# Normalising x ahead of the wait for the feature constants, loading those constants ahead of the rotation tables, and 14 idle matmuls in front of the work

## The chip, the cores and the metric

One Trainium2 chip; the program runs on its 8 cores, one batch element of x to a core, with no traffic between cores. The time is that of the slowest core, in microseconds (us) on the device. A profiled execution gives a span for each core (first to last instruction) and a time of its own for the whole run.

## The reference, cut to what matters

Each core computes, for its 256 x 128 slice of x, two blocks, each with a layer norm before and after it and a residual:

```
x = x + layernorm(attn(layernorm(x)))     # A: linear attention, 16 heads of 8, 64 features a head
x = x + layernorm(ffn(layernorm(x)))      # B: two layers of windowed softmax attention (8 heads of 64) + gated GELU
```

The change touches the first microseconds of A:

```
qkv = layernorm(x) @ Wqkv + bqkv
q, k = q / |q|, k / |k|                                 # per head
feat = exp(clip(proj(q or k, omega) * sqrt(2 node) - node, -20, 20)) / sqrt(32) * sqrt(weight)
out = causal linear attention of feat(q), feat(k), v
```

`omega`, `node` and `weight` are the feature constants. With the biases of q, k and v, a block mask that sums squares over a head, and an owner mask, they are loaded as one pack of 128 rows, `feat_sb`.

## The kernel before, in words

The engines run five instruction streams written out by hand; each stream is in program order and streams meet only at semaphores. Nothing is planned or reordered by a program, so the order of the lines is the order on the engine.

The stages that matter here, each on both 128-row tiles of x:

1. **Loads.** SyncE issues x, `feat_sb` (170 KB), `attn_sb` (448 KB, masks and output projection of A), then the weights of B (L276 to L282). ScalarE issues `first_sb` (256 KB, identity and Wqkv), then `rot_sb` (512 KB, rotation tables and masks of B) (L421, L422). The two engines have a DMA queue each.
2. **Statistics.** VectorE takes mean and variance of x (L610, L613), GpSimd makes the inverse root (`inverse_roots`, L302 and L304), and VectorE normalises x into `xn` (helper at L596). Between the two, VectorE waits for `feat_loaded` and prepares two columns of constants (L616 to L618).
3. **Constants.** When `feat_sb` is there, GpSimd makes a root of the nodes (L313, L315) and spreads omega over the heads, `omega_pad`, in two halves (L318). Then it builds the rotation tables `t_cos` and `t_sin` from `rot_sb` (L332, L336), twelve operations.
4. **Projection.** TensorE transposes `xn` (L932), ScalarE copies the transpose out (`xnT`, L419), TensorE multiplies by Wq and Wk (L936). ScalarE squares q and k with their biases (L434), VectorE adds the biases (L632), TensorE sums the squares (L944) and makes v (L941), VectorE floors the sums (L636), ScalarE turns them into inverse norms through Ln and Exp (L441, L444), VectorE multiplies (`a_qkn`, L590).
5. **Features and attention A** (from L959), then B.

Since each stream is in order, ScalarE's `quad` operation (L430) stands behind its copy of `xnT`, and VectorE's small operations on `quad` (L625 to L629) stand between `xn` and `a_qk`.

TensorE also runs matmuls of zeros whose result nobody reads (helper `idle`, L924): 10 in front of the first transpose, 1 behind the transposes, 12 ahead of the features (L959). They use the engine while it would wait.

Of the kernel before, what the change touches and what calls it, by code (L numbers as in the profile page):

```python
# [113 lines left out]
def build(nc, x_in, first_in, feat_in, attn_in, rot_in, b_in, c_in, out):  # L114
    with ExitStack() as ctx:
        def sb(name, shape, dt=F32):
            return ctx.enter_context(nc.sbuf_tensor(name, shape, dt))
# [5 lines left out]
        def pack_tile(pack, name):  # L123
            at, n = columns(pack)
            tile = sb(name, [P, n])
            return tile, {k: tile[:, s] for k, s in at.items()}

        x1 = sb("x1", [P, UPS, CH])
        first_sb, first = pack_tile("first", "first_sb")
        feat_sb, feat = pack_tile("feat", "feat_sb")  # L130
        attn_sb, attn = pack_tile("attn", "attn_sb")
        rot_sb, rot = pack_tile("rot", "rot_sb")
# [21 lines left out]
        xn = sb("xn", [P, UPS, CH])  # L154
# [76 lines left out]
        LN_X = 0  # L231
# [5 lines left out]
        tiles = range(UPS)  # L237
        block = ctx.enter_context(nc.Block())

        def cols(bank, at, n):  # L240
            return ps[:, bank, at:at + n]
# [8 lines left out]
        feat_home = [cols((0, 1, 6, 7, 0, 1, 0, 1)[h], 0, BANK) for h in range(2 * STEPS_A)]  # L250
# [23 lines left out]
        @block.sync  # L274
        def _(sp):
            sp.dma_start(x1[:], x_in).then_inc(x_loaded, 16)  # L276
            sp.dma_start(feat_sb[:], feat_in).then_inc(feat_loaded, 16)
            sp.dma_start(attn_sb[:], attn_in).then_inc(attn_loaded, 16)
            sp.dma_start(b_sb[0][:], b_in[0]).then_inc(b_loaded[0], 16)
            sp.dma_start(c_sb[0][:], c_in[0]).then_inc(c_loaded[0], 16)  # L280
            sp.dma_start(b_sb[1][:], b_in[1]).then_inc(b_loaded[1], 16)
            sp.dma_start(c_sb[1][:], c_in[1]).then_inc(c_loaded[1], 16)  # L282
            for u in tiles:
                sp.wait_ge(f_sb, u + 1)
                sp.dma_start(out[:, u], f_y[:, u]).then_inc(out_stored, 16)
            sp.wait_ge(out_stored, UPS * 16)
# [128 lines left out]
        def _(act):  # L415
# [3 lines left out]
                return A.activation(dst, src, ACT.Copy)  # L419

            act.dma_start(first_sb[:], first_in).then_inc(first_loaded, 16)  # L421
            act.dma_start(rot_sb[:], rot_in).then_inc(rot_loaded, 16)  # L422
            A.preload_act_table_set("natural_log_exp_and_others")

            act.wait_ge(xnT_ps, UPS)
# [160 lines left out]
        def _(dve):  # L586
# [8 lines left out]
            def normalised(out, t, u):  # L595
                return V.tensor_scalar(out, t, st2[:, u, 0:1], rstd[:, u:u + 1], ALU.subtract, ALU.mult)  # L596
# [16 lines left out]
                last = V.bn_aggr(st2[:, u], st6[:, u, 0:6])  # L613
            last.then_inc(var_ready, 1)

            dve.wait_ge(feat_loaded, 16)  # L616
            V.tensor_scalar(quad[:, 2:3], feat["weight"], 1.0 / A_M, 2.0 ** -63, ALU.mult, ALU.max).then_inc(feat_ready, 1)
            V.tensor_scalar(quad[:, 4:5], feat["weight"], 0.0, None, ALU.is_gt)  # L618
            dve.wait_ge(rstd_ready, LN_X + 1)
            for u in tiles:  # L620
                normalised(xn[:, u], x1[:, u], u).then_inc(xn_ready, 1)

            dve.wait_ge(quad_logs, 1)

# [293 lines left out]
        def _(pe):  # L918
            T = nc.tensor

            def idle(n, home):

                for _ in range(n):
                    T.matmul(home, zeros[:, 0:P], zeros[:, 0:home.shape[-1]], start=True, stop=True)  # L924

            pe.wait_ge(zeros_ready, 1)
            idle(10, feat_home[0])

            pe.wait_ge(first_loaded, 16)
            for u in tiles:  # L930
# [403 lines left out]
```

## Time and profile before

| | us |
|---|---|
| median of 3 runs | 110.07 (109.78 to 110.41) |
| time of the profiled execution | 110.11 |
| its span on the slowest core, core 1 | 108.3 |
| spans of the eight cores | 106.5 to 108.3 |

In that execution TensorE is busy for 89.1 us (82% of the span), VectorE for 72.9 (67%), ScalarE for 55.0 (51%), GpSimd for 38.1 (35%). The busy shares are averages over stages: in the first 17 us TensorE is partly kept busy by the matmuls of zeros. The granted clock is a share of TensorE's full 2.4 GHz; 0.5 is 1.2 GHz. In a timeline row the first number is the start, the second the time that the row covers, and what stands in brackets is how long the engine had been idle before it and for whom.

### The profile page before, as it was taken

Reading aid. Unit: us, or ns where it says so; the run is one execution under the profiler, and the core shown is the slowest. Engines: PE = TensorE matmul, PEld = TensorE weight load, DVE = VectorE, ACT = ScalarE, POOL = GpSimd, SP = SyncE. Lnnn points to the kernel's source line nnn. Section 1 sums busy time; section 2 is a strip of 40 time slices with the busy share of each in tenths; the row PEclk is TensorE's granted clock in tenths of the full one; section 3 lists DMA queues with packets and bytes.
Section 4 is the critical chain, followed back from the end, with each engine's and each line's share of the span. In section 5 each row is a group of like instructions: output and inputs, shape, how many; then the busy total and the mean of one; then the engine's idle time right before and its main releaser. Section 6 shows DMA issues by size and latency. Waiting matters only on the chain.

```text
span 108.3 us, 2134 instructions; the slowest of 8 cores (106.5 to 108.3 us)
## 1 busy us (share of the span) xinstructions
PE 89.1 (82%) x776; PEld 61.9 (57%) x776; DVE 72.9 (67%) x190; ACT 55.0 (51%) x127; POOL 38.1 (35%) x72
## 2 busy tenths in 40 slices
PE   5808996899997695897799989987987799979930
PEld 2205841576877351366488868853456589857820
DVE  1215551778766859999788465449999787665581
ACT  3001453983510033773998835448773998725500
POOL 5049940055414326587200043004588000044041
PEclk9995589999999999999999999999999999999997
DMA  2999998000000000000000000000000000000001
GB/s 38 242 286 288 318 306 311 12 0 6 0 6 3 0 0 0 3 6 0 3 0 0 6 0 0 0 0 0 0 0 6 3 0 0 6 0 0 0 0 48
DMA packets 1594, 5.14 MB, mean 47 GB/s; under 512 B 176, under 2 KB 688, under 8 KB 1328
## 3 DMA queue, kind: packets, MB, share of 16 engines
q1 hardware_dynamic: 1296, 4.22, 12.6%
q10 hardware_dynamic: 288, 0.79, 2.9%
q8 instruction: 6, 0.10, 0.4%
q14 instruction: 4, 0.03, 0.1%
HBM read 4.88 MB, written 0.13 MB: 46 GB/s over the span
## 4 chain that ended last, share of the span: by engine, by line
PE 43%; DVE 20%; issue 15%; DMA 6%; POOL 6%; ACT 4%; POOLq 3%; SPq 0%; DVEq 0%
DMA feat_sb<-feat_in 6%; PE ps L965 5%; PE ps L1154 5%; DVE b_ra L590 5%; PE ps L924 4%; POOL rstd L304 4%; PE ps L1115 4%; PE ps L1130 4%; PE ps L1012 4%; DVE b_rot L590 3%; DVE b_rb L590 3%; PE ps L959 3%; DVE b_ss L768 3%; PE ps L1174 2%; PE ps L936 2%
## 5 line engine op out<-in xcount | busy, mean ns | idle before, releaser
L302 POOL TENSOR_TENSOR st<-st,eps_col 128x1 f32<-128x1 f32 (+1 forms) x11 | 2.1, 190 | 39.3 <-DVE st L825 26.6
L924 PE MATMUL ps<-zeros 128*128 128x512 bf16 (+1 forms) x46 | 14.5, 419 | 1.2 <-DVE zeros L604 1.2
L1068 PE MATMUL ps<-b_sb,hT 128*128 128x512 f32 x24 | 11.9, 605 | 2.2 <-ACT hT L419 1.5
L515 ACT ACTIVATE b_p<-ps,b_nb,b_rnn 128x128 f32<-128x128 f32 x32 | 11.6, 478 | 0.0
L924 PEld LDWEIGHTS ps<-zeros 128*128 128x128 bf16 x46 | 5.0, 113 | 6.9 <-issue 3.8
L1115 PEld LDWEIGHTS ps<-b_kT,b_qT 64*64 64x64 f32 (+1 forms) x96 | 6.5, 151 | 3.9 <-ACT b_kT L419 2.8
L1115 PE MATMUL ps<-b_kT,b_qT 64*64 64x128 f32 (+1 forms) x96 | 7.8, 278 | 1.1 <-ACT b_qT L419 1.1
L344 POOL TENSOR_TENSOR a_S<-a_S,attn_sb 128x512 f32<-128x512 f32 x3 | 4.4, 1473 | 10.9 <-ACT a_S L419 10.9
L965 PEld LDWEIGHTS ps<-a_f 64*128 64x128 f32 x72 | 5.4, 186 | 4.4 <-DVE a_f L657 3.2
L965 PE MATMUL ps<-a_f 64*128 64x128 f32 (+1 forms) x72 | 6.6, 321 | 1.4 <-DVE a_f L657 1.4
L453 ACT ACTIVATE a_exp<-ps,quad 128x512 f32<-128x512 f32 x8 | 5.7, 775 | 4.2 <-PE ps L959 4.2
L361 POOL TENSOR_TENSOR b_ra<-b_ra,b_rb 128x512 f32<-128x512 f32 x4 | 5.1, 1277 | 7.4 <-DVE b_rb L590 7.2
L1068 PEld LDWEIGHTS ps<-b_sb,hT 128*128 128x128 f32 x24 | 4.0, 189 | 5.5 <-issue 3.3
L373 POOL TENSOR_TENSOR b_rot<-b_ra,b_rb 128x512 f32<-128x512 f32 x4 | 5.9, 1463 | 3.2 <-DVE b_rb L590 3.2
L304 POOL TENSOR_TENSOR rstd<-st,pow_cols 128x1 f32<-128x1 f32 (+1 forms) x11 | 6.3, 570 | 1.6
L486 ACT ACTIVATE b_sq<-ps 128x512 f32<-128x512 f32 x8 | 4.8, 599 | 3.8 <-PE ps L1068 3.8
L1154 PE MATMUL ps<-b_v,b_pT 128*128 128x65 f32 (+1 forms) x64 | 6.7, 248 | 0.0
L1200 PE MATMUL ps<-c_hT,c_sb 128*128 128x128 f32 (+1 forms) x48 | 6.4, 277 | 0.0
L787 DVE TENSOR_REDUCE b_mx<-ps 128x4 f32<-128x512 f32 x8 | 5.5, 684 | 1.1 <-PE ps L1115 1.1
L1200 PEld LDWEIGHTS ps<-c_hT,c_sb 128*128 128x128 f32 (+1 forms) x48 | 5.7, 179 | 0.6 <-issue 0.5
L1154 PEld LDWEIGHTS ps<-b_v,b_pT 128*128 128x128 f32 (+1 forms) x64 | 6.0, 164 | 0.0
L1073 PE MATMUL ps<-first_sb,b_rot 128*128 128x128 f32 x32 | 4.6, 278 | 1.8 <-DVE b_rot L590 1.4
(134 smaller groups left out, 205.2 us busy)
## 6 DMA issues: line engine op xcount, KB each, us to landing
b_sb<-b_in SPq DMA_DIRECT2D x2, 1024.0 KB, 13.1
c_sb<-c_in SPq DMA_DIRECT2D x2, 601.0 KB, 14.4
rot_sb<-rot_in ACTq DMA_DIRECT2D x1, 512.0 KB, 8.2
attn_sb<-attn_in SPq DMA_DIRECT2D x1, 448.0 KB, 8.8
first_sb<-first_in ACTq DMA_DIRECT2D x1, 256.0 KB, 3.9
feat_sb<-feat_in SPq DMA_DIRECT2D x1, 170.0 KB, 6.6
x<-x_in SPq DMA_DIRECT2D x1, 128.0 KB, 3.7
result<-f_y SPq DMA_DIRECT2D x2, 64.0 KB, 1.6
```

Source lines behind the costliest of these rows:

```text
L304: G.tensor_tensor(rstd[:, u:u + width], var, pow_cols[:, 1:2].broadcast_to([P, width]), ALU.pow).then_inc(rstd_ready, 1)
L373: G.tensor_tensor(b_rot[:, u, 0], b_ra[:, u, 0], b_rb[:, u, 0], ALU.add).then_inc(q_sum, 1)
L453: A.activation(a_exp[:, h // 2 % 2, h % 2], feat_home[h], ACT.Exp, bias=quad[:, 5:6], scale=quad[:, 1:2]).then_inc(feat_exp, 1)
L515: last = A.activation(b_p[:, u, n], s_home[u][:, half, (n % HP) * KEYS:(n % HP + 1) * KEYS], ACT.Exp, bias=b_nb[:, u, n:n + 1], scale=b_rn ...
L590: return V.tensor_tensor(out, a, b, ALU.mult)
L787: V.tensor_reduce(out=b_mx[:, u, here], in_=s_home[u][:, half].rearrange("p (k j) -> p k j", j=KEYS), axis=AXX, op=ALU.min).then_inc(mx_sb, 1)
L924: T.matmul(home, zeros[:, 0:P], zeros[:, 0:home.shape[-1]], start=True, stop=True)
L965: return T.matmul(aS_home[r][:, hh, at:at + queries.stop - queries.start], f[rows, 1, keys * P:(keys + 1) * P], f[rows, 0, queries], start ...
L1068: T.matmul(home[u], hT[:, u * P:(u + 1) * P], b_w[l]["wqkv"][:, z * INNER:(z + 1) * INNER], start=True, stop=True).then_inc(done, 1)
L1115: last = T.matmul(s_home[u][queries, half, k * KEYS:(k + 1) * KEYS], b_qT[rows, u, k, queries], b_kT[rows, k, slots, :], start=False, stop ...
L1154: last = T.matmul(b_o_home[queries, half, at:at + VCOL], b_pT[:, u, n, queries], seen, start=True, stop=True)
L1200: last = T.matmul(home[u][c][0:HROWS[c]], c_w[l]["w1"][:, at:at + HROWS[c]], c_hT[:, u], start=True, stop=True)
```

## The change

Three edits. On VectorE, the wait for the inverse root and the two normalisations move ahead of the wait for `feat_loaded` and its two operations. Of the loads, `feat_sb` moves from SyncE's queue, where it stood second, to ScalarE's, where it stands second behind `first_sb`; `rot_sb` moves from there to SyncE's, third, behind x and `attn_sb`. And TensorE runs 14 instead of 10 matmuls of zeros ahead of the first transpose.

```diff
         def _(sp):
             sp.dma_start(x1[:], x_in).then_inc(x_loaded, 16)
-            sp.dma_start(feat_sb[:], feat_in).then_inc(feat_loaded, 16)
             sp.dma_start(attn_sb[:], attn_in).then_inc(attn_loaded, 16)
+            sp.dma_start(rot_sb[:], rot_in).then_inc(rot_loaded, 16)
             sp.dma_start(b_sb[0][:], b_in[0]).then_inc(b_loaded[0], 16)
...
             act.dma_start(first_sb[:], first_in).then_inc(first_loaded, 16)
-            act.dma_start(rot_sb[:], rot_in).then_inc(rot_loaded, 16)
+            act.dma_start(feat_sb[:], feat_in).then_inc(feat_loaded, 16)
...
+            dve.wait_ge(rstd_ready, LN_X + 1)
+            for u in tiles:
+                normalised(xn[:, u], x1[:, u], u).then_inc(xn_ready, 1)
             dve.wait_ge(feat_loaded, 16)
             V.tensor_scalar(quad[:, 2:3], feat["weight"], 1.0 / A_M, 2.0 ** -63, ALU.mult, ALU.max).then_inc(feat_ready, 1)
             V.tensor_scalar(quad[:, 4:5], feat["weight"], 0.0, None, ALU.is_gt)
-            dve.wait_ge(rstd_ready, LN_X + 1)
-            for u in tiles:
-                normalised(xn[:, u], x1[:, u], u).then_inc(xn_ready, 1)
...
             pe.wait_ge(zeros_ready, 1)
-            idle(10, feat_home[0])
+            idle(14, feat_home[0])
```

## Rows read from the trace of the kernel before

**Rows 1.** The cores: span and mean granted clock.

```profile
core 1: 108.3 us, clock 0.961
core 2: 106.5 us, clock 0.984
```

**Rows 2.** The chain of waits of core 1: start, length, what.

```profile
1.16 6.58 DMA feat_sb<-feat_in
```

**Rows 3.** The timeline of core 1, to the projection and the features.

```profile
5.79 0.70 POOL L304 TENSOR_TENSOR rstd<-st,pow_cols 128x2 f32<-128x2 f32 x1
7.90 0.59 DVE L596 TENSOR_SCALAR xn<-x,st,rstd 128x128 f32<-128x128 f32 x2
8.38 0.66 PE L932 MATMUL ps<-first_sb,xn 128*128 128x128 f32 x2 [3.35 <-DVE xn L596]
9.36 0.19 ACT L430 ACTIVATE quad<-quad 128x1 f32<-128x1 f32 x1
9.52 2.07 PE L936 MATMUL ps<-xnT,first_sb 128*128 128x256 f32 x4
16.92 1.14 PE L959 MATMUL ps<-a_qkn,omega_pad 32*128 32x512 f32 x8
```

**Rows 4.** The timeline of core 0, from the transposes to the squares.

```profile
7.64 0.49 PE L932 MATMUL ps<-first_sb,xn 128*128 128x128 f32 x2 [2.01 <-DVE xn L596]
8.61 1.24 PE L936 MATMUL ps<-xnT,first_sb 128*128 128x256 f32 x3 [0.26 <-ACT xnT L419]
9.46 0.47 ACT L434 ACTIVATE a_sq<-ps,feat_sb 128x256 f32<-128x256 f32 x1 [0.81 <-PE ps L936]
```

**Rows 5.** The timeline of core 2, from the projection to the features.

```profile
9.23 2.07 PE L936 MATMUL ps<-xnT,first_sb 128*128 128x256 f32 x4
11.37 0.60 PE L944 MATMUL ps<-a_sq,feat_sb 128*128 128x256 f32 x2
12.46 2.75 PE L924 MATMUL ps<-zeros 128*128 128x512 bf16 x12
13.97 0.99 DVE L590 TENSOR_TENSOR a_qkn<-a_qk,a_rn 128x256 f32<-128x256 f32 x2 [0.70 <-ACT a_rn L444]
15.15 0.97 PE L959 MATMUL ps<-a_qkn,omega_pad 32*128 32x512 f32 x4
```

**Rows 6.** Core 1, stretches: length, busy time of each engine, granted clock, DMA.

```profile
5.10:7.90 2.80, 0.00 (x0) 0.00 (x0) 0.31 (x5) 0.00 (x0) 0.98 (x3) 0.97 0.99 273
8.00:11.30 3.30, 2.87 (x7) 1.92 (x8) 1.65 (x7) 0.95 (x3) 3.15 (x9) 0.50 0.91 282
11.40:14.70 3.30, 3.30 (x12) 2.33 (x11) 1.79 (x5) 1.04 (x4) 3.30 (x11) 0.52 0.97 312
```

**Rows 7.** Core 2, stretches of the same view.

```profile
11.50:15.10 3.60, 3.60 (x19) 1.85 (x17) 2.55 (x8) 1.98 (x6) 3.18 (x10) 1.00 0.98 319
38.80:42.00 3.20, 1.62 (x5) 0.42 (x3) 3.06 (x8) 1.15 (x4) 2.04 (x3) 1.00 0.00 0
```

**Rows 8.** The DMA issues on core 1: size, and us from issue to landing.

```profile
rot_sb<-rot_in ACTq DMA_DIRECT2D x1, 512.0 KB, 8.2
attn_sb<-attn_in SPq DMA_DIRECT2D x1, 448.0 KB, 8.8
first_sb<-first_in ACTq DMA_DIRECT2D x1, 256.0 KB, 3.9
feat_sb<-feat_in SPq DMA_DIRECT2D x1, 170.0 KB, 6.6
x<-x_in SPq DMA_DIRECT2D x1, 128.0 KB, 3.7
```

**Rows 9.** Core 1: GpSimd's work on constants and tables, and VectorE beside it.

```profile
8.74 2.04 POOL L318 TENSOR_TENSOR omega_pad<-feat_sb 128x512 f32<-128x512 f32 x2
9.95 0.85 DVE L629 TENSOR_TENSOR quad<-quad,feat_sb 128x1 f32<-128x1 f32 x1
10.86 0.45 POOL L332 TENSOR_TENSOR t_cos<-rot_sb 128x128 f32<-128x128 f32 x1
```

## The prediction

> **What bounds the kernel now.** I read the cores first, because the time is that of the slowest: core 1 has 108.3 us at clock 0.961, core 2 has 106.5 at 0.984 [rows 1]. The profiled execution took 110.11 us, so 1.8 lie outside core 1's span; the median of the runs, 110.07, is the same within 0.04, so what is taken off core 1's span can be taken off the median.
>
> Then the chain of waits of core 1. It begins with the load of the feature constants, issued at 1.16 and landed at 7.74 [rows 2]. The timeline shows what hangs on it [rows 3]: the inverse root of the variance is ready at 5.79 + 0.70 = 6.49, but VectorE starts `xn` only at 7.90, behind its wait for those constants. TensorE's first transpose starts at 8.38, the projection at 9.52, the features (L959) at 16.92.
>
> From the features on the cores do the same in the same time: core 1 needs 108.3 - 16.92 = 91.4 us, core 2 106.5 - 15.15 = 91.35 [rows 1, 3, 5]. So the question is only when L959 starts on the slowest core, and what differs between cores is in front of it.
>
> Last I read the stretches with their granted clock. On core 1 TensorE did nothing between 5.10 and 7.90, and then had clock 0.50 (1.2 GHz) in 8.00 to 11.30 and 0.52 in 11.40 to 14.70 [rows 6]. Core 2 has the full clock again from 11.50 [rows 7]. That second stretch at half clock is the 1.77 us by which core 1's L959 is later than core 2's.
>
> **The change part by part.**
>
> *xn ahead of the constants.* Removed is VectorE's wait from 6.49 to 7.90. After: root 6.49, a step of 0.04, xn to first transpose 0.48 (7.90 to 8.38 [rows 3]), transpose to projection 0.97 at the full clock (7.64 to 8.61 on core 0 [rows 4]; 1.14 at half clock, 8.38 to 9.52 on core 1). The projection starts at 6.49 + 0.04 + 0.48 + 0.97 = 7.98 instead of 9.52: 1.54 less. `first_sb`, which the transpose needs, has landed at about 0.72 + 3.9 = 4.6 [rows 8], so nothing new is late there. The two operations on constants now come after xn; their cover is the wait for the transpose.
>
> *The idle matmuls.* The 10 end at 5.03 on core 1, as the transposes' bracket tells (8.38 - 3.35 [rows 3]). Twelve take 2.75 us at full clock, 0.23 each [rows 5], so 14 end near 5.9. With the transpose at 7.01 the pause shrinks from 3.35 us to about 1.1. A stretch in which TensorE is busy for 1.62 of 3.20 us kept clock 1.00 [rows 7]; 5.10 to 7.90 will have some 0.8 of idle matmuls and 0.7 of transposes in it, and the stretch before is full. I take it that the clock stays up, and keep the other case as a rival. Where the clock rises late on a core, the four cost up to twice as much, 1.8 instead of 0.9, and can end a few tenths after its xn; such cores have no other delay, and the slowest core doesn't feel it.
>
> *From the projection to L959 at full clock.* The squares start 0.85 after the projection on core 0 (8.61 to 9.46), and take 0.47 [rows 4]; 0.10 later the sums of squares can start, 1.42 after the projection. Core 2 runs the rest at full clock: sums 11.37 to L959 15.15, 3.78 [rows 5, 7]. Together 5.20, against 16.92 - 9.52 = 7.40 on core 1: 2.20 less. In that lane two things end together on core 2, the twelve idle matmuls (12.46 + 2.75 = 15.21) and `a_qkn` (13.97 + 0.99 = 14.96) [rows 5].
>
> *GpSimd beside it.* The tables begin right behind `omega_pad` and its memsets, at 10.86 on core 1 [rows 9], 3.12 after the constants. They will run from about 10.5 to 14.5, and `a_qkn` (now near 12.0 to 12.9) moves into them. VectorE's L629, a product of two SBUF tiles, took 0.85 us for one column and ended at 10.80, with `omega_pad`'s end at 10.78 [rows 9]; so such an operation waits for GpSimd's current one. A `t_cos` lasts 0.45 [rows 9]. `a_qkn` can lose from 0 to 0.9, of which 0.2 is covered by the idle matmuls; its pair took 0.99 on core 2 with tables beside it. I take 0.15.
>
> By the Trainium skill (SBUF — State Buffer, "Who interferes with whom") a VectorE instruction with two SBUF inputs is fully blocked by a GpSimd instruction that reads SBUF and started first. This row agrees; if it struck both `a_qkn` in full, the sum would be 0.55 higher than mine.
>
> *The loads.* `feat_sb` (170 KB) now stands behind `first_sb`, and moves beside `attn_sb` (448 KB) where it moved beside `rot_sb` (512 KB). Before, it moved between the landing of x at 0.73 + 3.7 = 4.4 and 7.74, 3.3 us. By bytes, 618/682 of that is 3.0: landing at 7.4. The bounds: 5.2, if after `first_sb` it had for itself the 290 GB/s or so that the core gets in these stretches (273 to 312 [rows 6]), and 9.35, where `rot_sb` landed from the same place in the same queue (1.15 + 8.2 [rows 8]). Ln (L430), 0.16 ahead of the projection as on core 1 [rows 3], wants it near 7.8, and the squares at 8.83 need it done; from landing to Ln's end there are 0.5, so anything up to 8.3 costs nothing, and a landing at 9.35 costs 1.0. L629 would start near 8.4, as `omega_pad` does (landing + 1.0): in its way it costs nothing or, if stuck behind both halves, up to 0.9. `rot_sb` lands last of the five, near 9.5 (the bytes ahead of the B weights are the same), and GpSimd wants it at 10.5. The tables are done by 14.5, and GpSimd's next work in its stream needs scores, which come behind the features, so behind L959 and ScalarE's Exp: it has cover there. `attn_sb` lands earlier than now. The B weights keep their place in the bytes; they are wanted some 20 us after they land.
>
> *The sum.* L959 at 7.98 + 5.20 + 0.15 = 13.33; plus 91.4 gives a span of 104.7; plus 1.8 gives 106.5, 3.6 us (3.3%) less than now.
>
> **The rivals.**
>
> *One stretch at half clock stays on the slowest core.* For: which core loses how much differs in one execution with one program, so the moment at which the clock is set matters, and eight cores are eight draws. Against: every pause left in front is at most 1.1 us, and pauses like these passed at full clock [rows 7]. Price: core 2 with one stretch takes 15.15 - 9.23 = 5.92 from projection to L959 [rows 5], 0.72 over 5.20; core 1's second cost 7.40 - 5.92 = 1.48. So 106.5 becomes 107.2 to 108.0, say 107.6. The same price holds if the stretch falls behind the features.
>
> *Both stretches stay.* Then only the 1.54 goes: 108.6. Against it speaks that core 1's stretch followed 2.8 us of nothing.
>
> The Trainium skill (TensorE: Matmul & The Clock Gate, "HAM oscillation — how this bites in real kernels") warns of idle gaps that bring the engine back to the low clock. The gap that is taken away here is of that kind, and its rows agree; a gap left over would be the first of these two rivals.
>
> *The constants become the bound.* Behind `first_sb` they land at 8.9 to 9.4 like `rot_sb` now; the squares wait for the bias: 0.6 to 1.0 more, 107.3. Against: it is a third of `rot_sb`'s bytes.
>
> *Slower than before.* The work in front is now shorter, and the pause of L959 to L965 comes earlier; if the clock falls there, features, scores and values, where TensorE is busy most of the time, run at 1.2 GHz. Half clock doubles dense work; it outweighs the 3.6 gained from 7.2 us of half clock on, more than core 1's two stretches together [rows 6]; 10 us of it would cost 5.0 and give 111.5. Core 1's whole run has mean clock 0.961, which its two stretches in front and the run's end account for, so this is small.
>
> *The change doesn't do what it says:* the transpose waits for something else (`first_sb`, or idle matmuls at low clock to the end), and the time stays within 0.5 of now.
>
> **How the numbers follow.** All warm 0.60; one stretch 0.22; both 0.05; constants late 0.07; nothing gained 0.03; slower 0.03. The forecast's own range is 105.9 to 107.1: down 0.6 for a core whose x lands as early as core 0's (first transpose 0.74 earlier than core 1's), up 0.6 for both `a_qkn` or L629 blocked. For 8 in 10 the range takes in the one-stretch case: 105.8 to 108.0. What this kernel's measurement can tell from no change is about 0.5%, 0.55 us. Faster by more than that: 0.60 + 0.22 + 0.05 + 0.07, 0.94; same 0.03; slower 0.03.
>
> **What would show it.** In the changed profile: xn at 6.5 on core 1, right behind the root; no bracket over 1.5 us ahead of the first transpose; projection 1.45 to 1.5 behind the root; granted clock 1.00 from 5 to 15 us on all cores, and cores within 0.7 us of each other; L959 near 13.3 and 91.4 us from it to the end. Wrong would be: a clock of 0.5 anywhere between 6 and 17 us on the slowest core; VectorE's wait for `feat_sb` ending after 8.3; L629 or `a_qkn` a microsecond long; a remainder from L959 other than 91.4.

## The result, and the profile after

The changed kernel takes 106.93 us (median of 4 runs, 106.86 to 107.19) against 110.24 for the kernel before in the same set (109.78 to 110.79): a ratio of 0.9725, 95% interval 0.9684 to 0.9767, 3.3 us less. The forecast was 106.5, range 105.8 to 108.0. Six more runs in a later set, below, gave 106.60 and a ratio of 0.9692 (0.9656 to 0.9728). Medians here and below are over all executions, while ratios and their intervals leave out those in which one die was slower than the other or which lie over 1.5% above the kernel's fastest.

The cores of the changed kernel, spans and mean granted clock, against [rows 1]:

```profile
core 1: 104.3 us, clock 0.990
core 6: 104.2 us, clock 1.000
core 7: 105.1 us, clock 0.996
```

Core 7 is the slowest; the other five lie between 104.4 and 104.8. The profiled execution took 106.97, 1.9 more than core 7's span. No core is under 0.99, where the kernel before had 0.960 to 0.984.

The chain of waits of core 7 (start, length, what) no longer starts with the constants, as it did in [rows 2]; it starts with x:

```profile
0.73 4.31 DMA x<-x_in
...
11.20 2.59 PE ps L924 x12
```

The timeline of core 7, the rows that answer to [rows 3 to 5] (start, time covered, idle before and for whom):

```profile
1.18 5.15 PE L924 MATMUL ps<-zeros 128*128 128x512 bf16 x14 [1.18 <-DVE zeros L604]
6.38 0.70 POOL L304 TENSOR_TENSOR rstd<-st,pow_cols 128x2 f32<-128x2 f32 x1
7.12 0.60 DVE L596 TENSOR_SCALAR xn<-x,st,rstd 128x128 f32<-128x128 f32 x2 [1.25 <-POOL rstd L304]
7.61 0.49 PE L932 MATMUL ps<-first_sb,xn 128*128 128x128 f32 x2 [1.28 <-DVE xn L596]
8.32 0.15 DVE L620 TENSOR_SCALAR quad<-feat_sb 128x1 f32<-128x1 f32 x1 [0.60 <-DMA feat_sb<-feat_in]
8.58 1.13 PE L936 MATMUL ps<-xnT,first_sb 128*128 128x256 f32 x4 [0.26 <-ACT xnT L419]
9.11 0.15 DVE L629 TENSOR_TENSOR quad<-quad,feat_sb 128x1 f32<-128x1 f32 x1
11.03 2.75 PE L924 MATMUL ps<-zeros 128*128 128x512 bf16 x12
12.54 1.04 DVE L590 TENSOR_TENSOR a_qkn<-a_qk,a_rn 128x256 f32<-128x256 f32 x2 [0.65 <-ACT a_rn L444]
13.73 1.43 PE L959 MATMUL ps<-a_qkn,omega_pad 32*128 32x512 f32 x8
```

Read it from the root: ready at 7.08, xn at 7.12, transpose at 7.61, projection at 8.58, features at 13.73. The pair of projections covers 1.13 us instead of 2.07. L959 has no bracket: TensorE comes straight from the twelve idle matmuls ahead of it, which end at 11.03 + 2.75 = 13.78, as the chain above says too, while `a_qkn` is done at 12.54 + 1.04 = 13.58. So it is on all 16 cores of the two executions of this kernel that were profiled. These matmuls of zeros hold L959 back, here by at most 0.15 us. No run tried fewer of them. From the features to the end are 105.1 - 13.73 = 91.4 us, as before. So all of the gain is in front of L959: 16.92 on the slowest core before, 13.73 now, 3.2 us.

Stretches of core 7 (length, busy time by engine, granted clock, DMA), against [rows 6]:

```profile
5.50:7.60 2.10, 0.83 (x4) 0.22 (x3) 0.77 (x5) 0.00 (x0) 0.90 (x2) 1.00 0.98 265
7.70:11.30 3.60, 3.34 (x17) 2.38 (x18) 1.98 (x11) 1.70 (x6) 2.78 (x5) 1.00 1.03 319
11.40:15.00 3.60, 3.60 (x20) 1.49 (x17) 1.93 (x6) 1.53 (x5) 3.60 (x12) 1.00 0.99 306
```

The full clock holds from 5.5 to 15.0.

One thing in the changed profile is not as forecast. On core 3 (its timeline and then its loads, KB and us from issue to landing, against [rows 8]) x came early and the constants late:

```profile
7.49 1.13 PE L936 MATMUL ps<-xnT,first_sb 128*128 128x256 f32 x4 [0.26 <-ACT xnT L419]
8.57 0.15 DVE L620 TENSOR_SCALAR quad<-feat_sb 128x1 f32<-128x1 f32 x1 [1.94 <-DMA feat_sb<-feat_in]
8.75 0.20 ACT L430 ACTIVATE quad<-quad 128x1 f32<-128x1 f32 x1 [1.32 <-DVE quad L620]
...
attn_sb<-attn_in SPq DMA_DIRECT2D x1, 448.0 KB, 7.1
first_sb<-first_in ACTq DMA_DIRECT2D x1, 256.0 KB, 3.4
feat_sb<-feat_in ACTq DMA_DIRECT2D x1, 170.0 KB, 7.4
```

The constants land at 1.15 + 7.4, 8.55, and ScalarE has waited 1.32 us for them. On the eight cores they landed at 7.88 to 8.55; before, at 7.00 to 7.91. On four cores (2, 3, 5 and 6) L959 comes 5.36 to 5.79 behind the projection instead of 5.15: there this wait, not x, sets it. None of them is the slowest core here, because x landed at 5.04 on core 7. In the profiled execution of the later set the slowest core, 5 (104.7), was one of four that the constants bound.

### The profile page after: what moved, and what is told of

It reads as the page before. It is cut to its first block, busy times and chain, and to the rows that moved or that the text cites. A ratio compares the mean times of both kernels' runs of the same rounds, so it can differ in the third digit from the quotient of the medians.

```text
span 105.1 us, 2142 instructions; the slowest of 8 cores (104.2 to 105.1 us)
## 1 busy us (share of the span) xinstructions
PE 88.1 (84%) x780; PEld 61.0 (58%) x780; DVE 72.4 (69%) x190; ACT 55.0 (52%) x127; POOL 38.4 (37%) x72
## 2 busy tenths in 40 slices
DMA packets 1594, 5.14 MB, mean 49 GB/s; under 512 B 176, under 2 KB 688, under 8 KB 1328
## 4 chain that ended last, share of the span: by engine, by line
PE 42%; DVE 21%; issue 16%; POOL 7%; ACT 5%; DMA 4%; POOLq 3%; DVEq 0%
PE ps L965 6%; PE ps L1154 6%; POOL rstd L304 5%; DVE b_ra L590 5%; PE ps L924 4%; DMA x<-x_in 4%; PE ps L1115 4%; PE ps L1130 4%; PE ps L1012 4%; DVE b_rot L590 4%; DVE b_rb L590 3%; PE ps L959 3%; DVE b_ss L768 3%; POOLq L303 2%; PE ps L1174 2%
## 5 line engine op out<-in xcount | busy, mean ns | idle before, releaser
L924 PE MATMUL ps<-zeros 128*128 128x512 bf16 (+1 forms) x50 | 15.3, 415 | 1.2 <-DVE zeros L604 1.2
L965 PEld LDWEIGHTS ps<-a_f 64*128 64x128 f32 x72 | 5.4, 186 | 4.1 <-DVE a_f L657 2.9
L965 PE MATMUL ps<-a_f 64*128 64x128 f32 (+1 forms) x72 | 6.6, 321 | 1.1 <-DVE a_f L657 1.1
```

What stands on the lines that cost most here:

```text
L965: return T.matmul(aS_home[r][:, hh, at:at + queries.stop - queries.start], f[rows, 1, keys * P:(keys + 1) * P], f[rows, 0, queries], start ...
```

## The experiments

Theory: the gain is two terms, an earlier projection (first edit) and a full clock (first and third edit together), and the moved loads add nothing. Rivals: one edit does it all; or the loads are part of it. Times are medians, ratios go against the kernel before on the same chip. Four kernels shared the first chip (kernel before: 110.4), four the second (110.08), two the third (109.94), two the fourth (110.12).

**The first edit alone.**

```diff
+            dve.wait_ge(rstd_ready, LN_X + 1)
+            for u in tiles:
+                normalised(xn[:, u], x1[:, u], u).then_inc(xn_ready, 1)
             dve.wait_ge(feat_loaded, 16)
...
-            dve.wait_ge(rstd_ready, LN_X + 1)
-            for u in tiles:
-                normalised(xn[:, u], x1[:, u], u).then_inc(xn_ready, 1)
```

> The kernel before with the first edit alone: x is normalised ahead of the wait for the feature constants; loads and the 10 idle matmuls as before. Theory A (the earlier projection and the clock are two gains, and the clock needs the pause ahead of the transposes to be short, so the idle matmuls too): the idle matmuls end at 5.0 to 5.6, the slowest core's transposes come near 7.0, the pause is 1.4 to 2 us; some cores still get a stretch at 1.2 GHz between 8 and 15 us, and the time is 107.5 to 109. Theory B (the earlier transposes alone keep the clock up): no stretch at 1.2 GHz, 106.7 to 107.2, as with all three edits.

107.72 us (107.08 to 108.73), ratio 0.9739 (0.9696 to 0.9782). In the profiled execution (108.17) six cores had spans of 103.6 to 104.8, and two of 105.7 and 106.3. One of the two, core 6, beside core 5, which kept its clock (TensorE's timeline of core 6, then of core 5):

```profile
6.67 0.49 PE L932 MATMUL ps<-first_sb,xn 128*128 128x128 f32 x2 [1.69 <-DVE xn L596]
7.63 2.07 PE L936 MATMUL ps<-xnT,first_sb 128*128 128x256 f32 x4 [0.26 <-ACT xnT L419]
...
6.96 0.49 PE L932 MATMUL ps<-first_sb,xn 128*128 128x128 f32 x2 [1.33 <-DVE xn L596]
7.93 1.13 PE L936 MATMUL ps<-xnT,first_sb 128*128 128x256 f32 x4 [0.26 <-ACT xnT L419]
```

After a pause of 1.69 us core 6 ran the projections at half clock (0.53 in 7.90 to 11.20), after 1.33 core 5 did not. Theory A held: order alone gives most of the gain, and it is still 1.3 us slower than the kernel with 14 idle matmuls added, on the same chip (106.44, below).

**The second edit alone.**

```diff
-            sp.dma_start(feat_sb[:], feat_in).then_inc(feat_loaded, 16)
             sp.dma_start(attn_sb[:], attn_in).then_inc(attn_loaded, 16)
+            sp.dma_start(rot_sb[:], rot_in).then_inc(rot_loaded, 16)
...
-            act.dma_start(rot_sb[:], rot_in).then_inc(rot_loaded, 16)
+            act.dma_start(feat_sb[:], feat_in).then_inc(feat_loaded, 16)
```

> The kernel before with the second edit alone: feature constants second on ScalarE's queue, rotation tables third on SyncE's. In the changed kernel the constants landed at 7.85 to 8.55 against 7.0 to 8.0 before. Theory A: with xn still behind them, the transposes move to 8.8 to 9.0, and the time is 0.5 to 1 us over before, 110.7 to 111.2. Rival (that execution only happened to have late loads, the new place is as good or better, landing at 7.4 as I had forecast): 109.7 to 110.2.

110.65 us (110.36 to 111.18, 12 runs), ratio 1.0025 (0.9999 to 1.0051). VectorE's timeline on its slowest core, 7, and the load's row:

```profile
8.64 0.15 DVE L617 TENSOR_SCALAR quad<-feat_sb 128x1 f32<-128x1 f32 x1 [4.46 <-DMA feat_sb<-feat_in]
...
feat_sb<-feat_in ACTq DMA_DIRECT2D x1, 170.0 KB, 7.5
```

On its eight cores the constants landed at 7.97 to 8.82. The lateness is the load order's own, and the rival (7.4, as I had forecast) is out. The medians differ by 0.25 us, less than expected, and the interval just covers no difference.

This run also shows that the recorded clock can miss a stretch. Core 0, its clock in a stretch with the transposes and projections in it, and the projections:

```profile
9.46:14.40 4.94, 4.89 (x15) 3.54 (x16) 2.63 (x8) 1.51 (x5) 4.94 (x14) 1.00 0.99 299
10.59 2.07 PE L936 MATMUL ps<-xnT,first_sb 128*128 128x256 f32 x4
```

The record says 1.00 and the mean of the core is 0.989, but the projections take the 2.07 us of half clock, as they do on all eight cores of this run. A mean clock near 1 is therefore no proof; the cover of L936 is the surer sign.

**The third edit alone.** `idle(14, feat_home[0])` for `idle(10, feat_home[0])`.

> The kernel before with the third edit alone: 14 idle matmuls. Theory A: xn still waits for the constants, transposes at 8.0 to 8.6; the pause shrinks from 3.3 to 2.4 us, the clock still falls for one or two stretches; 109.5 to 110.3. Rival (four more matmuls are enough for the clock by themselves): the projection starts as before near 9.4 at full clock, L959 near 14.8, time 108.0.

109.34 us (107.77 to 110.82), ratio 0.9803 (0.9731 to 0.9875). Both theories were too simple. TensorE's timeline of core 7, which lost its clock, and of core 3, which kept it:

```profile
8.50 0.49 PE L932 MATMUL ps<-first_sb,xn 128*128 128x128 f32 x2 [1.64 <-DVE xn L596]
9.46 1.92 PE L936 MATMUL ps<-xnT,first_sb 128*128 128x256 f32 x4 [0.26 <-ACT xnT L419]
...
8.29 0.49 PE L932 MATMUL ps<-first_sb,xn 128*128 128x128 f32 x2 [2.29 <-DVE xn L596]
9.26 1.13 PE L936 MATMUL ps<-xnT,first_sb 128*128 128x256 f32 x4 [0.26 <-ACT xnT L419]
14.39 0.94 PE L959 MATMUL ps<-a_qkn,omega_pad 32*128 32x512 f32 x4
```

Six cores kept the full clock even with xn late, and reached L959 at 13.86 to 14.39; core 1 and core 7 did not, at 15.72 and 16.10, and they set the time. The core with the longer pause (2.29) kept its clock, the one with 1.64 lost it. So the length of a pause of this size does not decide by itself. That it matters when the pause falls is my reading; no run here tests it. With eight cores in every execution the metric mostly finds one that loses: five of the six executions had a core at a mean clock of 0.974 or less.

**The clock by itself.** `idle(20, feat_home[0])`, all else as before.

> The kernel before with 20 instead of 10 idle matmuls, so that TensorE never pauses ahead of the transposes, while xn still waits for the constants: the clock's part by itself. Theory A (clock and earlier projection are separate terms, 2.2 and 1.5 on the slowest core): no core gets a stretch at 1.2 GHz behind the first transposes; projection still 8.6 to 9.5, L959 5.2 to 5.4 behind it, so 13.9 to 14.8 and 107.5 to 108.1. Rival (the clock falls for another reason than the pause): half clock stays, 109 or more.

108.35 us (107.81 to 110.39, 4 runs), ratio 0.985 (0.9768 to 0.9931). In the profiled execution the spans were 105.1 to 106.1 and it took 107.91. TensorE's timeline of its core 5:

```profile
8.70 0.49 PE L932 MATMUL ps<-first_sb,xn 128*128 128x128 f32 x2 [1.04 <-DVE xn L596]
9.66 1.13 PE L936 MATMUL ps<-xnT,first_sb 128*128 128x256 f32 x4 [0.26 <-ACT xnT L419]
14.80 0.70 PE L959 MATMUL ps<-a_qkn,omega_pad 32*128 32x512 f32 x2
```

xn is as late as in the kernel before, yet L959 comes 5.14 after the projection, against 7.40 in [rows 3]; on all eight cores the pair of projections covers 1.13. That is the clock's term alone: 108.3 to 106.1 on the slowest core of the two profiled executions, 2.2 us. The medians give less, 109.94 to 108.35, 1.6 us: the time is above theory A's 107.5 to 108.1, and in two of the four executions (110.39 and 108.80) one core had a span of 108.6 or 107.0, the first at a mean clock of 0.974. So even 20 idle matmuls do not seem to keep the clock on every core in every execution. The remaining 1.0 to 1.4, from 106.1 to the 104.7 to 105.1 of the changed kernel, is the earlier projection.

**The changed kernel with its loads put back** (first and third edit), and, on the second chip, both once more.

> The changed kernel with its loads put back: feature constants second on SyncE's queue, rotation tables second on ScalarE's. Theory A (the moved loads gave nothing, they made the constants late on most cores, and the slowest core is bound by x): constants land at 7.0 to 8.0, no ScalarE wait of 1.3 us for them, full clock, 106.4 to 107.0, 0 to 0.5 less than the changed kernel's 106.9. Rival (the moved loads are part of the gain): slower than the changed kernel, 107.3 or more.

> The changed kernel itself once more, so that it stands on the same chip as the others of this call. Both theories: 106.9, all cores at full clock, L959 bound by x on the core where x lands last and by the feature constants (landed 7.9 to 8.6) on the others.

> The changed kernel with the loads put back, again, beside the changed kernel on one chip. Theory A (the moved loads cost): 0.3 to 0.6 us less than the changed kernel, 106.4. Rival (the half microsecond between 106.93 and 106.44 was the chip or the draw): within 0.2 of it.

On the first chip 106.44 (106.28 to 108.10), ratio 0.9629 (0.9591 to 0.9666). That looked like half a microsecond for the old loads. On the second, side by side: changed kernel 106.60 (106.52 to 106.88), loads put back 106.55 (106.25 to 106.79), ratios 0.9692 and 0.9684 with intervals that cover each other. The rival won: no difference beyond the intervals of about 0.4 us, and the first reading came from comparing across sets. Why late constants then cost nothing shows in the two traces. TensorE's timeline of core 4 in the changed kernel, and of core 2 with the loads put back:

```profile
1.18 6.04 PE L924 MATMUL ps<-zeros 128*128 128x512 bf16 x14 [1.18 <-DVE zeros L604]
7.05 0.38 PE L932 MATMUL ps<-first_sb,xn 128*128 128x128 f32 x2
...
1.18 6.11 PE L924 MATMUL ps<-zeros 128*128 128x512 bf16 x14 [1.18 <-DVE zeros L604]
7.12 0.38 PE L932 MATMUL ps<-first_sb,xn 128*128 128x128 f32 x2
```

Neither transpose row has a bracket: TensorE came straight from its idle matmuls. xn was there to be transposed at 6.3, but the clock had risen late on these cores, and fourteen matmuls of zeros took until 7.1. With the loads put back this held six of eight cores, the slowest (104.6) among them. So in the changed kernel's execution three things put L959 at 13.0 to 13.2 on one core or another: x landing near 4.5, constants landing near 8.3, idle matmuls ending near 7.1. Taking one away leaves the other two.

**The changed kernel with 10 idle matmuls** (first and second edit).

> The changed kernel with 10 idle matmuls. Theory A (the four idle matmuls are worth what they were worth without the moved loads, 107.7 against 106.4, because they decide how many cores get a stretch at 1.2 GHz behind a pause of 1.3 to 2 us): 107.7 to 108.3, with one to three of eight cores at a mean clock near 0.97 in a run. Rival (late constants already bound most cores, so that the clock is hidden behind them): 107.0 to 107.3.

107.57 us (107.51 to 108.46), ratio 0.9794 (0.975 to 0.9837). The profiled execution had two cores with a stretch at half clock, at 105.4 and 105.7; L959 came at 14.11 and 14.36 there and at 12.45 to 13.37 on the rest. The four idle matmuls are worth 1.0 us on top of the other two edits (107.57 to 106.60 on one chip), a little less than theory A had.

**Constants first.** The third way to order the loads, with the first and third edit:

```diff
             sp.dma_start(x1[:], x_in).then_inc(x_loaded, 16)
+            sp.dma_start(first_sb[:], first_in).then_inc(first_loaded, 16)
             sp.dma_start(attn_sb[:], attn_in).then_inc(attn_loaded, 16)
...
+            act.dma_start(feat_sb[:], feat_in).then_inc(feat_loaded, 16)
             act.dma_start(rot_sb[:], rot_in).then_inc(rot_loaded, 16)
```

> The changed kernel with another order of loads: SyncE loads x, then the identity and Wqkv, then the attention masks; ScalarE loads the feature constants first and then the rotation tables. Theory A (what a load needs to land is set by the rows that move beside it on both queues): constants land near 4.6, the identity near 5, x not later than now; neither binds, L959 is 6.6 us behind the root on every core, 105.6 to 106.2. Rival (the identity, 0.8 us later, becomes the bound of the transposes, or x lands later beside the constants): 106.4 or more.

107.59 us (106.87 to 109.38), ratio 0.9757 (0.971 to 0.9805). Its core 3, the loads and TensorE's transposes:

```profile
rot_sb<-rot_in ACTq DMA_DIRECT2D x1, 512.0 KB, 7.9
first_sb<-first_in SPq DMA_DIRECT2D x1, 256.0 KB, 7.2
feat_sb<-feat_in ACTq DMA_DIRECT2D x1, 170.0 KB, 3.1
...
8.41 0.44 PE L932 MATMUL ps<-first_sb,xn 128*128 128x128 f32 x2 [2.53 <-DMA first_sb<-first_in]
```

The constants landed at 3.7 to 4.4, as hoped. The identity did not land at 5 but at 6.9 to 8.4. The rival won, and it names the error in my way of sizing loads: `first_sb` has 128 rows and moves beside the 128 rows of `rot_sb`, and although it is half the bytes it lands only 0.2 to 1.1 us ahead of it. In the changed kernel's first profile the constants landed 0.2 to 0.3 us behind the attention masks on all eight cores, though they are under half their bytes. A load that is second on its queue lands about with its neighbour on the other queue, though not exactly: in the kernel before, the constants landed 0.3 to 1.6 us ahead of the tables beside them, three times their bytes.

The Trainium skill (DMA: Bandwidth & Descriptors, "Queues, rings and completion order") has both queues as rings on the same 16 engines, which take turns between them, and has a semaphore increment land only after that engine's earlier writes on all its queues. The landings agree, 8.55 for the constants and 8.26 for the masks on core 3. The packets that ScalarE's queue moved on core 3 between 5.0 and 7.8 us (number, MB, share) tell more:

```profile
q10 hardware_dynamic: 86, 0.10, 19.0%
```

More than half of the constants' 170 KB moved in this stretch, while masks and tables moved on the other queue. So their own data is late, as taking turns makes it, and not only the increment behind it.

**x in halves.** Each queue first loads one tile of x; then the constants on one and the identity pack on the other; 12 idle matmuls; first edit.

```diff
-            sp.dma_start(x1[:], x_in).then_inc(x_loaded, 16)
+            sp.dma_start(x1[:, 0], x_in[:, 0]).then_inc(x_loaded, 16)
             sp.dma_start(feat_sb[:], feat_in).then_inc(feat_loaded, 16)
...
+            act.dma_start(x1[:, 1], x_in[:, 1]).then_inc(x_loaded, 16)
             act.dma_start(first_sb[:], first_in).then_inc(first_loaded, 16)
...
-            dve.wait_ge(x_loaded, 16)
+            dve.wait_ge(x_loaded, 32)
```

> xn ahead of the constants; 12 idle matmuls; x loaded in two halves, one first on each queue; constants second on SyncE's queue and the identity with Wqkv second on ScalarE's, so that these two move beside each other; attention masks and rotation tables third. Theory A (a load lands about when the load that moves beside it on the other queue does, and small ones should be paired): x lands near 3.4 on all cores, identity and constants together near 5, nothing on TensorE's way but the idle matmuls; L959 at 11.9 to 12.7, 105.0 to 105.9. Rival (halving x into 512-byte rows or a third load on ScalarE costs as much as it gives, or the clock falls on some cores with 12): 106.4 or more.

108.13 us (106.84 to 109.70), ratio 0.9802 (0.9739 to 0.9865). The rival won. x landed early, the root was ready at 4.8 to 5.7, and two cores had the shortest spans of all runs, 103.2 and 103.3. But the identity landed at 5.4 to 7.6, and in five of six executions a core or two had a mean clock of 0.962 to 0.975. The identity took 2.3 to 4.0 us behind the second half of x, where I had allowed 1.6 (3.4 to 5).

**Both front loads in halves.** Each queue loads a half of x, then a half of the identity pack; then ScalarE the constants and tables, SyncE the masks; 12 and 14 idle matmuls.

```diff
+            sp.dma_start(x1[:, 0], x_in[:, 0]).then_inc(x_loaded, 16)
+            sp.dma_start(first_sb[:, 0:256], first_in[:, 0:256]).then_inc(first_loaded, 16)
             sp.dma_start(attn_sb[:], attn_in).then_inc(attn_loaded, 16)
...
+            act.dma_start(x1[:, 1], x_in[:, 1]).then_inc(x_loaded, 16)
+            act.dma_start(first_sb[:, 256:512], first_in[:, 256:512]).then_inc(first_loaded, 16)
+            act.dma_start(feat_sb[:], feat_in).then_inc(feat_loaded, 16)
             act.dma_start(rot_sb[:], rot_in).then_inc(rot_loaded, 16)
```

> xn ahead of the constants, 12 idle matmuls, and four loads in front in pairs of the same size: each queue loads one half of x and then one half of the pack with the identity and Wqkv; then ScalarE the constants and the rotation tables, SyncE the attention masks. Theory A (the loads that move side by side land together): x near 2.7, the identity near 4.5 as in the kernel before, constants 7.2 to 8; L959 is 5.9 us behind the constants' landing less 1.0, 12.2 to 12.9, and the slowest core 104.0 to 104.3: 105.7 to 106.2. Rival (with 12 idle matmuls the clock falls on some core in most executions, as in the kernel with x split): 107.5 to 108.3, one core or more near mean clock 0.97.

> The same with 14 idle matmuls. Theory A (the end of the idle matmuls, 7.1 us on cores where the clock rises late, holds the transposes back there, and the clock holds everywhere): 106.0 to 106.4, hardly under the changed kernel's 106.6, no core near 0.97. Rival (the clock falls here too, behind the wait for the constants that now comes after the projection): 107.5 or more.

107.39 (107.00 to 109.61), ratio 0.9741 (0.9707 to 0.9775), and 107.50 (107.04 to 109.69), ratio 0.9765 (0.9722 to 0.9808). In the profiled executions both halves of x were there at 2.8 to 3.7, and no gain came of it: the second half of the identity landed at 4.1 to 5.7, the constants at 7.5 to 8.9 (10.1 on one core), and L959 came over 5.2 us behind the projection on seven cores of eight with 12 idle matmuls and on five with 14. With 12, neither expectation named this outcome. With 14, the rival's number came (107.50), but of its five executions under 109 us only one (108.16) had a core under 0.98; the fall of the clock that it named, behind a wait for the constants, is there on core 3 of the profiled execution (109.69), where they landed at 10.1. So with x out of the way the constants are the bound: with 12 idle matmuls the slowest core is at 105.2 to 105.6 in the six of its eight executions under 108 us. Loads of the first one's core 6:

```profile
feat_sb<-feat_in ACTq DMA_DIRECT2D x1, 170.0 KB, 7.2
first_sb<-first_in ACTq DMA_DIRECT2D x1, 128.0 KB, 3.0
first_sb<-first_in SPq DMA_DIRECT2D x1, 128.0 KB, 4.0
x<-x_in ACTq DMA_DIRECT2D x1, 64.0 KB, 2.2
```

The profiled execution of the kernel with 12, at 109.01 well above its median, shows what the prediction's "slower than before" would look like on one core. Stretches of its core 4:

```profile
12.50:15.90 3.40, 1.83 (x15) 0.93 (x16) 1.29 (x3) 2.23 (x4) 2.35 (x7) 0.99 1.01 339
16.10:22.80 6.70, 6.70 (x40) 4.24 (x42) 3.33 (x6) 2.71 (x5) 2.99 (x7) 0.51 0.35 122
```

Its clock fell behind the pause between features and scores, for 6.7 us in which TensorE is never free, and from L959 to the end that core took 94.7 us instead of 91.4.

No tried version beats the changed kernel by more than the intervals.

## Why the prediction was right, and where it was not

- *xn ahead of the constants:* right. Root to projection 1.49 forecast, 8.58 - 7.08 = 1.50 measured. The first edit alone gives 2.7 of the 3.3 to 3.5 us, more than its 1.54, because it also shortens the pause: six of eight cores kept their clock. I had kept the two terms apart and told of the pause under the idle matmuls; they are joined.
- *The clock:* right in mechanism, and 0.20 off in size. 5.20 plus 0.15 forecast from projection to L959, 5.15 measured on core 7 and 5.14 with the clock alone. One reading was wrong but unused in the sum: the second stretch at half clock was put down as all of the 1.77 us between the L959 of cores 1 and 2, of which 0.29 is core 1's later projection (9.52 against 9.23). The rival at 0.22 was not seen: all 16 profiled cores have the pair of projections at 1.13, and in ten executions no core shows a mean clock under 0.98 or a span over 105.4. For the eight that were not profiled that is not proof, since the recorded clock can miss a stretch.
- *The idle matmuls:* needed, as argued, and worth 1.0. They ended at 6.2 to 6.4 on seven cores of the first profile, not near 5.9. Wrong was "the slowest core doesn't feel it": where the clock rises late they end at 7.1, and such a core reaches 104.6, level with the slowest.
- *The loads:* the step that failed. I scaled 3.3 us by bytes, 618 over 682, and got a landing at 7.4; it is 7.61 to 8.55 in the two executions of the changed kernel that were profiled, later than before and not earlier. The rival "the constants become the bound", at 0.07, is what happens on four cores of eight in both. There L959 comes 4.74 us behind the landing (13.12 and 8.38 on core 5, the slowest of the second), so even the latest landing, 8.55, gives 13.29, no more than x gives on its worst core. That the time held in spite of the failed step is luck in this sense: the two bounds happened to lie side by side.
- *GpSimd beside it:* `a_qkn` took 1.04 us for the pair beside the tables, against 0.99 in [rows 5], where tables stood beside it too. Without them it takes 0.82 (core 1 of the kernel before), so GpSimd costs it 0.2, and none of that reaches L959, which waits for the twelve idle matmuls. The 0.55 of the dearer case did not come. L629 took 0.15 instead of the 0.85 of [rows 9], since late constants let it go ahead of `omega_pad` (9.11 against 9.29).
- *The sum:* L959 at 13.33 forecast, 13.73 measured. The 0.40 is made of x: landed at 5.04 on core 7 where the forecast took core 1's 4.4, so root + 0.59, and the lane behind the projection - 0.20 (the squares start 0.73 behind it on core 7, not the 0.85 of core 0, whose clock fell in between). The rest behind L959 was 91.4 as forecast, and 1.9 instead of 1.8 lie outside the span. I had taken one core's landing of x as that of the slowest core; over eight cores the latest of a profiled execution is 4.2 to 5.0.
- *The cores:* forecast within 0.7 us of each other, measured 0.9 (104.2 to 105.1).

## What to carry to other kernels

When eight cores run the same stream and the slowest counts, look for the thing that differs between cores (here the landing of loads and the moment at which the clock changes) and plan for the worst draw of each. An in-order engine should never wait for a small constant ahead of work on the critical path that doesn't use it. After one bound is gone, measure the next ones together before tuning any of them: here x, constants and idle matmuls each held some core at nearly the same time, and none of the load orders tried was measurably better than the old one.

## What the runs showed of the hardware

- A load second on its queue lands within some tenths to 1.6 us of its neighbour on the other queue, and its own size says little: 256 KB took 3.4 us from issue first on its queue beside x, and 7.2 second on its queue beside 512 KB; 170 KB took 3.1 first and 7.4 second.
- Pauses of TensorE of 1.33 and 2.29 us ahead of the transposes kept the full clock, pauses of 1.64 and 1.69 on other cores lost it. What decides between them stays open. At half clock the pair of projections covers 2.07 us, at full clock 1.13.
- An operation of GpSimd is held up too when VectorE has two SBUF inputs at the same time. Core 7 of the changed kernel:

```profile
12.80 0.96 POOL L336 TENSOR_TENSOR t_sin<-rot_sb 128x64 f32<-128x64 f32 x2
14.13 0.59 POOL L336 TENSOR_TENSOR t_sin<-rot_sb 128x64 f32<-128x64 f32 x2
```

The second pair of `t_sin` ran beside `a_qkn` (12.54 to 13.58) and covers 0.96 us; the next covers 0.59.
- The reverse costs time behind L959. On five cores of the changed kernel's first profile (0, 2, 3, 5 and 6) and six of its second, the way from L959 to the end is 91.5 to 91.6 us, 0.1 to 0.2 longer than the 91.4 elsewhere; on these GpSimd is still at its tables 0.8 to 0.9 us after VectorE's first `a_f` starts. That operation (L657), on core 0 and on core 7 of the first profile:

```profile
14.84 0.71 DVE L657 TENSOR_SCALAR a_f<-a_exp,quad 128x512 f32<-128x512 f32 x1 [1.71 <-ACT a_exp L453]
15.69 0.55 DVE L657 TENSOR_SCALAR a_f<-a_exp,quad 128x512 f32<-128x512 f32 x1 [1.71 <-ACT a_exp L453]
```

On core 0 it starts 0.15 us before the end of a `t_cos` of GpSimd (14.53 to 14.99) and takes 0.16 longer; on core 7 the tables are done at 15.69. The first L965 comes 2.72 us behind L959 on core 0 and 2.56 on core 7. The prediction gave the late tables cover because it looked at GpSimd's own next work alone.
